# First FFN: the maximum of the fp8 rounding on GpSimd instead of VectorE, for seven of eight pieces

### What is the reference?

```python
def _fp8_matmul(x2d, w):
    scale_x = jnp.maximum(jnp.max(jnp.abs(x2d)) / FP8_MAX, 1e-06)
    scale_w = jnp.maximum(jnp.max(jnp.abs(w)) / FP8_MAX, 1e-06)
    x8 = (x2d / scale_x).astype(jnp.float8_e4m3fn)
    w8 = (w / scale_w).astype(jnp.float8_e4m3fn)
    out = jnp.matmul(x8.astype(x2d.dtype), w8.astype(x2d.dtype).T)
    return out * (scale_x * scale_w)
...
x2d = x.reshape(-1, shape[-1])          # 1024 x 256
h = _fp8_matmul(x2d, w_fc)              # 1024 x 1024
h = jnp.square(jax.nn.relu(h))
out = _fp8_matmul(h, w_proj)            # 1024 x 256
...
x = x + _L0_ffn_ref(_layernorm(x, axis=-1), L0_ffn_w_fc, L0_ffn_w_proj)
```

### What does the change do?

For pieces 1 to 7 the maximum is an instruction of GpSimd, which waits for ScalarE's square of the piece and, from piece 2, for VectorE to have finished the piece that used the same buffer. It signals `least_ready`, on which VectorE waits before its two additions. Piece 0 keeps its maximum on VectorE.

```diff
 def positive_to_fp8_grid(nc, steps, v, least, out):
-    steps.mark(nc.vector.tensor_scalar(least, v, FP8_LEAST, None, ALU.max))
-    steps.settle()
     steps.mark(nc.vector.scalar_tensor_tensor(out=v, in0=least, scalar=FP8_STEP, in1=v, op0=ALU.mult, op1=ALU.subtract))
     steps.settle()
     return nc.vector.scalar_tensor_tensor(out=out, in0=least, scalar=FP8_STEP, in1=v, op0=ALU.mult, op1=ALU.subtract)
...
             pool.wait_ge(neg_ready, 1)
+            for f in range(1, L0_FC):
+                pool.wait_ge(v_ready, f + 1)
+                if f >= 2:
+                    pool.wait_ge(h8_ready, f - 1)
+                nc.gpsimd.tensor_scalar(magics[:, f % 2, :], H[:, f, :], FP8_LEAST, None, ALU.max).then_inc(least_ready, 1)
...
             for f in range(L0_FC):
                 dve.wait_ge(v_ready, f + 1)
                 if f:
-                    dve.wait_ge(h8_ready, f)
+                    dve.wait_ge(least_ready, f)
+                else:
+                    steps.mark(nc.vector.tensor_scalar(magics[:, 0, :], H[:, 0, :], FP8_LEAST, None, ALU.max))
+                    steps.settle()
                 positive_to_fp8_grid(nc, steps, H[:, f, :], magics[:, f % 2, :], H8[:, f, :]).then_inc(h8_ready, 1)
```

More of the change, by code:

```diff
@@ L440, in l0_ffn @@
     kv_in, mask_in, minus_set, mask_turned, mask_ready, neg_ready = map(sem, ("l0f_kv_in", "l0f_mask_in", "l0f_minus", "l0f_mask_turned", "l0f_mask", "l0f_neg"))
+    least_ready = sem("l0f_least")
     key_mm, key_split, key_written, value_mm, value_ready = map(sem, ("l0f_key_mm", "l0f_key_split", "l0f_key_written", "l0f_value_mm", "l0f_value"))
```

### What does the profiler show before the change?

The page is one execution under the profiler, slowest core; times in us unless marked ns, Lnnn a source line. Parts: engine busy times, 40 slices in busy tenths (PEclk is TensorE's granted clock), DMA queues, the critical chain, the costliest instruction groups (busy, mean ns, idle before and its releaser), DMA issues. The chain is left out here.

```text
span 925.4 us, 17182 instructions
## 1 busy us (share of the span) xinstructions
PE 827.7 (89%) x6833; PEld 649.7 (70%) x6833; DVE 493.7 (53%) x1036; ACT 307.3 (33%) x496; POOL 215.8 (23%) x234
## 2 busy tenths in 40 slices
PE   4886768899999988998999999999998887898996
PEld 3673267654444776667888999999986565886675
DVE  4886886677883475434413343333217589542224
ACT  3245622155556434651111121221212342022441
POOL 1000000367879220000240000000060100243551
PEclk9999799899999999999999999999999989999999
DMA  7803217425210000005990011111031000542334
GB/s 224 268 10 103 75 32 184 94 55 151 55 37 2 24 1 1 3 3 170 391 397 18 29 36 46 35 39 37 23 92 60 9 2 2 167 135 82 103 97 154
DMA packets 63921, 79.77 MB, mean 86 GB/s; under 512 B 8723, under 2 KB 57091, under 8 KB 62563
## 3 DMA queue, kind: packets, MB, share of 16 engines
q1 hardware_dynamic: 58931, 68.10, 23.9%
q0 software_dynamic: 3408, 9.33, 2.9%
q10 hardware_dynamic: 1504, 1.25, 0.5%
HBM read 54.62 MB, written 23.63 MB: 85 GB/s over the span
## 5 line engine op out<-in xcount | busy, mean ns | idle before, releaser
L1882 PE MATMUL PS<-XN,arena 128*128 128x128 f32 x920 | 106.5, 275 | 0.0
L1882 PEld LDWEIGHTS PS<-XN,arena 128*128 128x128 f32 x920 | 104.6, 192 | 0.1
L1109 PE MATMUL PS<-ident 128*128 128x128 f32 x694 | 93.2, 286 | 9.9 <-PEq L2672 9.2
L1819 PE MATMUL PS<-XNT,arena 128*128 128x256 f32 x448 | 102.0, 385 | 0.0
L1109 PEld LDWEIGHTS PS<-ident 128*128 128x128 f32 x694 | 87.7, 201 | 13.0 <-issue 11.2
L988 DVE TENSOR_REDUCE arena<-PS 128x2 f32<-128x512 f32 x128 | 81.9, 685 | 25.5 <-PE PS L843 25.3
L1819 PEld LDWEIGHTS PS<-XNT,arena 128*128 128x128 f32 x448 | 86.0, 193 | 11.7
L955 ACT ACTIVATE arena<-PS 128x1024 f32<-128x1024 f32 x64 | 65.2, 1024 | 59.7 <-PE PS L865 57.3
L799 POOL TENSOR_TENSOR arena<-arena 128x1024 f32<-128x1024 f32 x32 | 75.2, 2353 | 21.3 <-PE PS L890 18.4
L2138 DVE TENSOR_TENSOR arena<-CTX,PS 128x256 f32<-128x256 f32 x56 | 23.4, 421 | 95.3 <-ACT CTX L2006 95.3
L2210 DVE TENSOR_TENSOR XN<-CTX,PS 128x640 f32<-128x640 f32 x23 | 18.9, 822 | 101.8 <-ACT CTX L2034 101.8
(11 more groups left out here) (317 smaller groups left out, 1397.3 us busy)
## 6 DMA issues: line engine op xcount, KB each, us to landing
arena<-in_l2f_gate_up SPq DMA_DIRECT2D x10, 1280.0 KB
arena<-in_l2f_down SPq DMA_DIRECT2D x10, 640.0 KB
scr_k<-arena SPq DMA_DIRECT2D x24, 192.0 KB, 2.5
arena<-scr_k SPq DMA_DIRECT2D x8, 576.0 KB
arena<-scr_q SPq DMA_DIRECT2D x24, 192.0 KB
arena<-in_l3f_gate_up SPq DMA_DIRECT2D x10, 352.0 KB
named_rows<-arena SPq DMA_DIRECT2D x1, 2967.0 KB, 26.7
arena<-named_rows SPq DMA_DIRECT2D x23, 129.0 KB, 2.1
```

The costliest lines, as they stand in the source:

```text
L1109: nc.tensor.matmul(T.PS[:, bank, 0:P], T.ident[:, :], T.ident[:, :], start=True, stop=True)
L1819: t = nc.tensor.matmul(PS[:, up_bank(n), half * QUARTER:(half + 1) * QUARTER], WSGU[p // 4][:, c, half * cols + starts[k]:half * cols + st ...
L1882: i = nc.tensor.matmul(HELD_GU[t % 2][:, j * P:(j + 1) * P], HELD[t % 2][j // chunks][:, c, j % chunks * P:(j % chunks + 1) * P], ROWST[:, ...
```

### What were the times without the change?

| what | before |
|---|---|
| time, median of 3 runs | 929.06 us (924.05 to 949.9) |
| profiled execution | 927.29 us, span 925.4 us |
| busy share of the span: PE, DVE, ACT, POOL | 89%, 53%, 33%, 23% |
| the stretch 106.6 to 130.0 us (23.4 us): PE, DVE, ACT, POOL busy | 17.17, 22.14, 11.16, 0.00 us |

### What was predicted before the run?

The prediction took VectorE to set the pace over the eight pieces; with GpSimd's maximum blocking the additions, a piece takes 2.60 + 1.2 = 3.8 us, 0.5 us more, so seven lose 3.3 us: 932 us, range 922 to 943 us.

### Faster or slower?

Change in run time: +0.59%.

The changed kernel took 931.88 us, median of 16 runs (926.94 to 947.77), beside 927.57 us of the kernel before; the ratio is 1.0059, with a 95% interval of 1.0035 to 1.0083. The ratio leaves out executions that fell into a second, slower state, so it is not quite that of the two medians. It is slower by some 0.6%, within the 2% of "same". The profiled execution took 930.66 us, its span 928.9 us.

The account below looks back on a forecast made before the run.

Parts of the forecast that it names:

- VectorE sets the pace, and its time reaches the block's end: In the eight pieces VectorE runs without idle time, 3.32 us a piece; TensorE waits for it at the last piece.
- The maximum leaves VectorE and saves 0.72 us a piece: In each moved piece, VectorE loses the maximum and its gap, 0.72 us, which leaves 2.60 us a piece.
- GpSimd's maximum at 1.2 us: Estimated time of the moved maximum of 1024 elements with one input on GpSimd; no row showed it.
- a fill: GpSimd's fill of 2048 elements took 1.81 us, taken as 0.9 us for 1024 without reading.
- the 3.9 us that the prediction scaled it to: Strongest way to slower: GpSimd's maximum at some 3.7 ns an element; blocked, 6.5 us a piece, 951 us in all.
- The two can't run together, so a piece takes the sum of both: GpSimd's maximum and VectorE's two-SBUF-operand additions wait for each other: 2.60 + 1.2 = 3.8 us a piece; chance 0.6.
- 3.8 us a piece and 932 us: Under blocking each piece takes 0.5 us more than now; seven pieces lose 3.3 us, giving 932 us.
- The case of free overlap: GpSimd's maximum runs beside VectorE's additions in less than 2.60 us; seven pieces save 5.0 us: 924 us; chance 0.35.

### Why was the prediction right, and where its steps missed?

The main cause of the outcome is that GpSimd's maximum and VectorE's additions get in each other's way. Each of the seven maxima lengthened one addition from 1.23 to between 1.94 and 2.09 us, 5.3 us in all, and three of the maxima were themselves held up behind an addition (3.43 to 3.60 us against 2.77 alone). With the additions' second operand read from PSUM, which leaves the rounding out, and the waits unchanged, no addition was lengthened, and the stretch from the first maximum to the last addition fell from 29.6 to 26.6 us; before the change it was 26.5 us. So the blocking makes up 3.0 of the 3.1 us that the stretch lost.

That nothing was gained even without it has a second cause: the maximum takes 2.77 us on GpSimd, where VectorE took 0.69, and up to piece 3 it waits for ScalarE's square of the piece. Piece 3's first addition started 12.7 us into the stretch with the blocking and without it, and 10.7 us before the change. All that the blocking cost lies behind that point: 16.9 us to the end with it, 13.9 us without it, and 15.8 us before the change.

- **VectorE sets the pace, and its time reaches the block's end: right for the kernel before, incomplete for the changed one.** TensorE started on the last piece 0.05 to 0.06 us after VectorE's last addition, before and after. With the change, though, VectorE stood idle for 4.0 us of the stretch, nearly all of it waiting for GpSimd, which up to piece 3 waited for ScalarE in turn.
- **The maximum leaves VectorE and saves 0.72 us a piece: right as a removal.** VectorE's maxima fell by 4.9 us in all.
- **GpSimd's maximum at 1.2 us: wrong, 2.77 us.** The estimate leaned to a fill, which reads nothing. The maximum with one tensor operand takes longer than GpSimd's addition of two tensors of the same size, 2.35 us. The small scalar instruction of GpSimd, 0.67 us for 128 elements a partition, was the one that warned: the 3.9 us that the prediction scaled it to are nearer to 2.77 than the 1.2 are.
- **The two can't run together, so a piece takes the sum of both: right that they collide, wrong in how far.** The sum with the true price, 2.60 + 2.77 us, would be 5.4 us a piece, and a kernel that ran each maximum with VectorE idle did take 5.51. With the change pieces followed at 3.77 us on average (26.41 us for seven), and at 3.61 us from piece 3 on. The maximum for piece 4 shows it: it started at 122.54 us and ran its 2.77 us undisturbed; the addition that started at 122.57 us took 2.09 us instead of 1.23 and ended at 124.66, 0.65 us ahead of the maximum, and the addition after it ran beside the maximum's rest at 1.23 us. So a maximum keeps an addition waiting for only some 0.7 to 0.9 us.
- **3.8 us a piece and 932 us: the size came out by luck.** A maximum of less than half its true length, taken as blocking through all of it, gives 3.8 us a piece. The measured 3.77 us are the mean of two other things: 4.0 us for the first three pieces, which took as long without any blocking, and 3.6 us for the last four, where the true maximum keeps an addition waiting for a quarter to a third of its length. The 932 us also start from 929.06 us, the median of three runs; that of 16 is 927.57 us.
- **The case of free overlap, 5 us faster, if the maximum runs beside the additions and takes less than their 2.60 us: its second condition was never met.** With the blocking gone by the operand in PSUM, the stretch gained nothing, because a maximum of 2.77 us takes longer than the 2.60 us, and because the maxima of pieces 2 and 3 had to wait for ScalarE's squares: VectorE waited 6.1 us for GpSimd in that kernel. Four buffers instead of two did not bring the gain either: additions still took 2.06 us and the stretch 29.35 us.

The Trainium skill, SBUF — State Buffer, section "Who interferes with whom", says that a VectorE instruction with two SBUF inputs contends with a GpSimd instruction that reads SBUF, and one with at most one SBUF input, outside the two-port modes, does not. The traces agree: 1.94 to 2.09 us against 1.22 us with an operand in PSUM. The Trainium skill, SBUF — State Buffer, section "Summary: rules for kernel authors", has the later of the two wait until the first has finished; here the addition that came second ended 0.65 us before the maximum did, so for this pair the measurement decides, and the block is partial.

What stays open: by the ratio the time rose by 0.59% (0.35 to 0.83), some 5.5 us, and by the two medians of all runs 4.3 us; the stretch accounts for 3.1 us, 0.34%, just below that interval. The rest isn't found in the two traces, which differ by 3 us either way in code that is the same. For the same reason the times of the experiments confirm little: the kernel with four buffers ran 0.2% below the kernel before (interval 0.6% below to 0.2% above), though its stretch was 2.9 us longer. The traces carry the reading.

### What carries over to other kernels?

Before work goes from VectorE to GpSimd, look at the operands of what VectorE does in the meantime: here each GpSimd maximum, which reads SBUF, cost one addition with two SBUF operands 0.7 to 0.9 us, as much as the 0.72 us that the move saved, and with one of the two operands in PSUM it cost nothing. The moved instruction must also be shorter, at GpSimd's own price, than the time VectorE needs for a piece, and its inputs must be ready that much earlier; take the price from a measured instruction of the same kind and size. When a forecast comes out, check its terms too: two wrong ones may have cancelled.

### What did the runs show of the hardware that was not expected?

- GpSimd's maximum of a 128 x 1024 f32 tensor with a constant took 2.77 us alone, 4 times VectorE's 0.69 us, and longer than GpSimd's sum of two such tensors, 2.35 us. The Trainium skill, GPSIMD Engine Reference, section "4.1 Engine selection", has one-input operations at roughly line rate; the trace differs, and the measurement decides: at 2.7 ns an element, against the 2.3 of the two-input sum, this one-input operation was not the cheaper of the two.
- A maximum of 2.77 us delayed an addition by only 0.71 to 0.86 us, and with the change one addition for each maximum. A maximum that started during an addition took longer the more of the addition was left: 3.43 us for the one that started 0.78 us before an addition ended, 3.60 us for one that started 0.98 us before (125.84 + 1.22 less 126.08).
- Reading an operand from PSUM cost VectorE's addition nothing: 1.22 us against 1.23 from SBUF.
